# Two transformer blocks: 32-row score tiles, v spread by DMA, normalising on ScalarE, a row maximum subtracted on TensorE

## The chip, the cores and the metric

The kernel runs on one core of a Trainium2 chip. The metric is the device time of one launch in microseconds (us). Engines are called as in the profile: PE is TensorE, DVE is VectorE, ACT is ScalarE, POOL is GpSimd, SP is SyncE, which issues DMAs.

## The reference, cut to what matters

Two conditioned transformer blocks run one after the other on `x` of 32 sequences x 32 tokens x 128 features, all in float32. Each block, with a vector `c` per sequence:

```python
ada = silu(c) @ Wada + bada               # six vectors per sequence: shift, scale, gate, twice
h   = ln(x) * (1 + scale_msa) + shift_msa # ln: mean, variance, eps 1e-6, no weights
q, k, v = h @ Wq (+ bq), h @ Wk (+ bk), h @ Wv (+ bv)   # 16 heads of 8; biases in layer 1 only
A   = softmax(s * q @ k.T)                # 32 x 32 for each sequence and head; s = 1/8, 1/sqrt(8)
x   = x + gate_msa * ((A @ v) @ Wo + bo)
h2  = ln(x) * (1 + scale_mlp) + shift_mlp
x   = x + gate_mlp * (gelu(h2 @ W1 + b1) @ W2 + b2)     # 512 hidden in layer 0, 256 in layer 1
```

## The kernel before

The 1,024 tokens lie as 8 tiles of 128 tokens (4 sequences each), in 4 chunks `c` of two tiles (256 tokens). Every step of the computation is a step `(kind, layer, chunk, part)`, and `PLACES` gives each one a place in one common order. Every engine issues its own steps in that order (`run`, inside `two_blocks`), strictly in sequence, and waits on semaphores; so the order is written out by hand, and the change brings a new list of places.

A chunk passes through a layer like this.

- *Normalising.* DVE takes statistics (`stat` L512, `aggr` L517). POOL adds epsilon (L377) and takes the power -0.5 (L382). `hat` scales the tokens: DVE does it (L528), except the second one in layer 0, which POOL does (L397). PE transposes the two tiles (`turn_hat`, L668), DVE multiplies by the scale (`mod`, L540), POOL adds the shift (`shift`, L404).
- *Projections.* PE forms k and q with features on the partitions (L684) and v with tokens on the partitions (L694), in two PSUM banks `lin` in turn. ACT writes k four times, each time with a mask that keeps one head of four (`mask_k`, L427); q four times, each time with a mask that keeps one group of 32 features (`copy_q`, L437); and v in four pieces of 32 tokens, each into its own column block of `v_own` (`copy_v`, L451). The rest of `v_own` holds zeros, and a column of ones that yields the sums of the softmax.
- *Scores.* Four heads form a group, two groups a `pair`. For each pair PE runs 16 products (32 matmul instructions, since a float32 product is two): 32 q columns with all 128 rows against the four masked copies of k (L710). They fill one of two PSUM banks `scb`. DVE takes the row maximum over 32 keys (`max`, L549) and subtracts it into SBUF (`sub`, L554), ACT takes the exponential there (`exp`, L458), DVE transposes 32 x 32 blocks (`turn`, L562).
- *Product with v.* 32 products (64 instructions, L725), then on DVE a reciprocal of the sums (`inv`), a multiplication (`norm`) and a transpose (`fold`); in layer 1 `turn_rows` and `rows` reorder the result.
- *Rest.* `proj` (L746), `gate` (L611), `turn_gate` (L668), `res` (L620), then a second normalising, `ff1` (L757), `gelu` (L466), `ff2` (L765), `gate`, `turn_gate`, `res`. SP stores each chunk after its last `res`.

PSUM has eight banks: two `lin`, one `vecb` for each chunk, two `scb`. A bank's next writer waits for its last reader. ACT runs all exponentials of a layer before the layer's first gelu. `keep_busy` gives PE 34 products on zeros at the start.

## Time and profile before

| | us |
|---|---|
| median of 3 runs (105.36 to 107.33) | 105.72 |
| span of the profiled execution, first to last instruction | 104.2 |
| PE busy | 85.2 (82%) |
| DVE busy | 80.2 (77%) |
| ACT busy | 64.2 (62%) |
| POOL busy | 33.4 (32%) |

The profile is of one execution. A busy share is an average over stages that have different limits, so the stages are looked at one by one. Matmuls overlap, and PE's busy time counts the latency of a lone one in full. Float32 matmuls of 32 columns in the stationary operand run side by side at four column positions of the array, so 32 of them with a mean of 275 ns fit into about one microsecond.

### The profile page before, as it was taken

What the parts mean: (1) busy time and instruction counts of PE and PEld (TensorE: products, weight loads), DVE (VectorE), ACT (ScalarE), POOL (GpSimd) and SP (SyncE); (2) the same over time, 40 slices, a digit from 0 to 9 for tenths busy, and PEclk for the clock granted to TensorE, in tenths of its full rate; (3) what the DMA queues carried; (4) which work ended last, traced back from release to release, by engine and by line L of the source; (5) the groups of instructions that cost most, each with busy time, mean ns of one, the idle gap of its engine ahead of it and who ended that gap; (6) DMA issues with size and microseconds to landing.
All of it is one profiled execution on the core that took longest, in us unless ns stands there. A gap on an engine that the chain in (4) does not pass through costs nothing.

```text
span 104.2 us, 3370 instructions
## 1 busy us (share of the span) xinstructions
PE 85.2 (82%) x1330; PEld 65.0 (62%) x1330; DVE 80.2 (77%) x230; ACT 64.2 (62%) x142; POOL 33.4 (32%) x75
## 2 busy tenths in 40 slices
PE   6977899979688869999579998968795479669980
PEld 6967787657465555785357675955585346356650
DVE  5788927999999598598231497999999997978441
ACT  5100799998958973244888899998999500303510
POOL 7549540000053225778640202032000032545200
PEclk9999999999999999999999999999999966999999
DMA  2997000000000000000000000000000000000112
GB/s 63 363 293 301 28 9 0 0 6 0 6 0 3 6 0 6 0 0 3 0 0 0 6 0 0 6 0 0 9 6 0 6 0 0 0 0 0 57 50 101
DMA packets 2175, 3.47 MB, mean 33 GB/s; under 512 B 240, under 2 KB 1648, under 8 KB 2160
## 3 DMA queue, kind: packets, MB, share of 16 engines
q1 hardware_dynamic: 2016, 3.15, 8.8%
q8 instruction: 11, 0.18, 0.7%
q10 hardware_dynamic: 144, 0.11, 0.3%
q14 instruction: 4, 0.03, 0.1%
HBM read 2.73 MB, written 0.52 MB: 31 GB/s over the span
## 4 chain that ended last, share of the span: by engine, by line
PE 36%; DVE 33%; issue 12%; ACT 7%; POOL 7%; DMA 3%; POOLq 0%; DVEq 0%; ACTq 0%
PE vecb L765 9%; PE lin L757 8%; DVE row_max L549 7%; DVE probs_T L562 6%; PE vecb L668 6%; DVE probs L554 5%; POOL rstd L382 5%; ACT v_own L451 4%; PE scb L710 4%; DMA vec<-vectors_dram 3%; PE vecb L746 3%; DVE gated L611 3%; PE lin L684 2%; DVE x_tok L620 2%; DVE att L578 2%
## 5 line engine op out<-in xcount | busy, mean ns | idle before, releaser
L466 ACT ACTIVATE hidden<-lin,vec 128x256 f32<-128x256 f32 x24 | 10.9, 474 | 21.6 <-PE lin L757 21.6
L377 POOL TENSOR_SCALAR var_eps<-mean_var 128x2 f32<-128x2 f32 x16 | 3.6, 225 | 45.5 <-DVE mean_var L517 43.4
L710 PE MATMUL scb<-kT_mask,qT_group 128*32 128x128 f32 x512 | 16.8, 275 | 1.0 <-ACT kT_mask L427 0.6
L710 PEld LDWEIGHTS scb<-kT_mask,qT_group 128*32 128x32 f32 x512 | 13.4, 109 | 4.2 <-issue 2.2
L404 POOL TENSOR_TENSOR x_mod<-x_mod,ada 128x256 f32<-128x256 f32 x16 | 9.7, 614 | 15.3 <-DVE x_mod L540 15.3
L757 PE MATMUL lin<-x_mod,w 128*128 128x256 f32 x48 | 13.8, 400 | 0.7 <-ACT kT_mask L427 0.7
L451 ACT ACTIVATE v_own<-lin 32x256 f32<-32x256 f32 x32 | 12.6, 392 | 0.6 <-PE lin L694 0.3
L611 DVE SCALAR_TENSOR_TENSOR gated<-vecb,vec,ada 128x256 f32<-128x256 f32 x16 | 7.5, 472 | 5.9 <-PE vecb L765 5.5
L382 POOL TENSOR_TENSOR rstd<-var_eps,half_neg 128x2 f32<-128x2 f32 x16 | 11.6, 726 | 1.0
L549 DVE TENSOR_REDUCE row_max<-scb 128x16 f32<-128x512 f32 x16 | 10.7, 672 | 1.5 <-PE scb L710 1.5
L562 DVE STREAM_TRANSPOSE probs_T<-probs 128x512 f32<-128x512 f32 x16 | 11.0, 697 | 1.2 <-ACT probs L458 1.2
L765 PE MATMUL vecb<-hidden,w 128*128 128x256 f32 x48 | 11.6, 381 | 0.0
L458 ACT ACTIVATE probs<-probs 128x512 f32<-128x512 f32 x16 | 10.1, 645 | 2.3 <-DVE probs L554 2.0
L684 PE MATMUL lin<-x_mod,w 128*128 128x256 f32 x32 | 10.3, 412 | 1.1 <-ACT v_own L451 0.6
L528 DVE TENSOR_SCALAR x_hat<-x_tok,mean_var,rstd 128x128 f32<-128x128 f32 x24 | 7.7, 368 | 4.4 <-POOL rstd L382 4.3
L554 DVE TENSOR_TENSOR probs<-scb,row_max 128x512 f32<-128x512 f32 x16 | 10.6, 675 | 0.2
L427 ACT ACTIVATE kT_mask<-lin,vec 128x256 f32<-128x256 f32 x16 | 6.3, 497 | 7.0 <-PE lin L684 6.9
L725 PE MATMUL vecb<-v_own,probs_T 128*32 128x36 f32 x512 | 6.3, 201 | 4.3 <-issue 2.6
L757 PEld LDWEIGHTS lin<-x_mod,w 128*128 128x128 f32 x48 | 7.9, 189 | 3.1 <-ACT kT_mask L427 0.9
L668 PE MATMUL vecb<-vec,x_hat 128*128 128x128 f32 x32 | 6.5, 292 | 4.0 <-DVE x_hat L528 2.3
L765 PEld LDWEIGHTS vecb<-hidden,w 128*128 128x128 f32 x48 | 8.7, 190 | 1.2 <-issue 0.2
L725 PEld LDWEIGHTS vecb<-v_own,probs_T 128*32 128x32 f32 x512 | 5.6, 110 | 6.1 <-issue 6.1
(52 smaller groups left out, 137.6 us busy)
## 6 DMA issues: line engine op xcount, KB each, us to landing
w<-weights_dram SPq DMA_DIRECT2D x2, 384.0 KB, 5.2
w<-weights_dram SPq DMA_DIRECT2D x1, 576.0 KB, 6.1
x_tok<-x_dram SPq DMA_DIRECT2D x4, 128.0 KB, 3.5
out_dram<-x_tok SPq DMA_DIRECT2D x4, 128.0 KB, 1.7
w<-weights_dram SPq DMA_DIRECT2D x2, 192.0 KB, 5.2
w<-weights_dram SPq DMA_DIRECT2D x1, 320.0 KB, 7.0
vec<-vectors_dram ACTq DMA_DIRECT2D x1, 104.0 KB, 3.2
```

What stands on the lines that cost most here:

```text
L382: pool.tensor_tensor(rstd[:, c], var_eps[:, c], half_neg[:], ALU.pow).then_inc(rstd_ready, 1)
L451: last = act.activation(v_own[rows, c, :, :, b, 0:CH].rearrange("p t h c -> p (t h) c"), lin_bank(use)[rows, 0:CW].rearrange("p (n c) -> p ...
L466: act.activation(hidden[:, c, f], lin_bank(use)[:, 0:CW], GELU[layer], bias=column(B_FF1[layer] + f)).then_inc(lin_taken, 1)
L549: dve.tensor_reduce(row_max[:, c, pair], score_columns(layer, c, pair), AX_X, ALU.max).then_inc(max_ready, 1)
L554: dve.tensor_tensor(probs[:, c, pair].rearrange("p (n k) -> p n k", k=SEQ), score_columns(layer, c, pair), row_max[:, c, pair].unsqueeze(2 ...
L562: dve.transpose(probs_T[:, c, pair], probs[:, c, pair]).then_inc(probs_turned, 1)
L668: last = pe.transpose(dst[:, P * t:P * (t + 1)], src(t), ident)
L684: pe.matmul(dst[:, 0:CW], w[layer][:, at:at + P], x_mod[:, c], start=True, stop=True).then_inc(lin_ready, 1)
L710: last = pe.matmul(bank[QUAD * b:QUAD * (b + 1), cols], qT_group[:, c, PAIR * pair + i, seq], kT_mask[:, c, :, seq], start=True, stop=True)
L725: last = pe.matmul(dst[QUAD * g:QUAD * (g + 1), t, :, h, :], probs_T[:, c, g // PAIR, q], v_own[:, c, tile, HPG * g + h], start=True, stop ...
L757: pe.matmul(dst[:, 0:CW], w[layer][:, at:at + P], x_mod[:, c], start=True, stop=True).then_inc(lin_ready, 1)
L765: last = pe.matmul(dst[:, 0:CW], w[layer][:, at:at + P], hidden[:, c, f], start=f == 0, stop=f == FF[layer] - 1)
```

## The change

- *Scores in 32-row tiles.* q is written once (`copy`, into `plain_T`) and not masked by group. A score product takes only the 32 rows of its group, for q and for the masked k, so it uses a 32 x 32 position of the array. A pair's two groups write to two PSUM banks: a score buffer is now a slot of two banks, half filled, and there are two slots. The other four banks form one pool for all other products; a program gives each writer the bank whose reader comes first in the order.
- *v by DMA.* ACT writes v once, tokens on the partitions with its column of ones, into `v_tok`. SP then issues four DMAs of 32 partitions x 1,152 bytes, each into its own block of `v_own` (`move_v`); the product with v waits for them.
- *Normalising.* A third group in the statistics, of count zero, carries epsilon, so that the variance comes with it. POOL takes the power; DVE negates the mean (`neg`); POOL multiplies the two (`center`); ACT scales and shifts the tokens, both tiles, in all four normalisings (`hat`).
- *Row maximum.* For pair 0 of each chunk DVE's maximum is negated, PE adds it to the scores in PSUM with two identity products of 256 columns (`shifted`), and ACT's exponential reads PSUM. Pair 1 is subtracted by DVE as before.
- The places of all steps are new; the order of a chunk's pairs is 1, then 0. The masked operand stays k, the plain one q. The memsets of ones into `v_own` (four on POOL) become one into `v_tok`.

The core of the diff:

```diff
+            def move_v(layer, c, _):
+                sp.wait_ge(act_taken, act_nth("copy_v", layer, c))
+                for b in range(SEQ_PER_TILE):
+                    rows = slice(QUAD * b, QUAD * (b + 1))
+                    sp.dma_start(v_own[rows, c, b], v_tok[rows, c]).then_inc(v_moved[c], 16)
...
-                pool.tensor_scalar(var_eps[:, c], mean_var[:, c, :, 1], EPS, None, ALU.add).then_inc(var_ready, 1)
...
+                pool.tensor_tensor(rstd[:, c], mean_var[:, c, :, 1], half_neg[:], ALU.pow).then_inc(rstd_ready, 1)
+            def center(layer, c, part):
...
+                pool.tensor_tensor(mean_rstd[:, c], mean_neg[:, c], rstd[:, c], ALU.mult).then_inc(mean_ready, 1)
...
+            def hat(layer, c, part):
+                act.wait_ge(mean_ready, nth("center", layer, c, part))
+                for t in range(CT):
+                    last = act.activation(x_hat[:, c, t], x_tok[:, CT * c + t], ACT.Identity,
+                                          scale=rstd[:, c, t:t + 1], bias=mean_rstd[:, c, t:t + 1])
...
-                for g in range(GROUPS):
-                    last = act.activation(qT_group[:, c, g], lin_bank(use)[:, 0:CW], ACT.Identity,
-                                          scale=column(GROUP0 + g), bias=bq_mask[:, g:g + 1] if layer else 0.0)
+                act.activation(plain_T[:, c], bank_of("plain", layer, c)[:, 0:CW], ACT.Identity,
+                               bias=column(B_PLAIN) if layer else 0.0).then_inc(act_taken, 1)
...
+                if pair in ON_PE:
+                    act.wait_ge(shifted_ready, nth("shifted", layer, c, pair))
+                    act.activation(probs[:, c, pair].rearrange("p (i n) -> p i n", i=PAIR), slot_of(layer, c, pair),
+                                   ACT.Exp, scale=SCORE_SCALE[layer]).then_inc(probs_ready, 1)
...
+                pe.wait_ge(act_taken, max(act_nth("mask", layer, c), act_nth("copy", layer, c)))
...
+                        for i in range(PAIR):
+                            group = slice(QUAD * (PAIR * pair + i), QUAD * (PAIR * pair + i + 1))
+                            seq = slice(P * t + SEQ * b, P * t + SEQ * (b + 1))
+                            last = pe.matmul(dst[QUAD * b:QUAD * (b + 1), i, P * t:P * (t + 1)],
+                                             plain_T[group, c, seq], masked_T[group, c, :, seq],
+                                             start=t == 0, stop=True, skip_group_check=True)
...
+            def shifted(layer, c, pair):
+                pe.wait_ge(max_ready, nth("max", layer, c, pair))
+                dst = slot_of(layer, c, pair)
                 for i in range(PAIR):
+                    most = row_max[:, c, pair, CT * HPG * i:CT * HPG * (i + 1)]
+                    last = pe.matmul(dst[:, i], ident, most.unsqueeze(2).broadcast_to([P, CT * HPG, SEQ]),
+                                     start=False, stop=True, skip_group_check=True)
+                last.then_inc(shifted_ready, 1)
...
+                pe.wait_ge(v_moved[c], 16 * SEQ_PER_TILE * (layer + 1))
```

## Rows read from the trace of the kernel before

**Rows 1.** Windows by stage: us, then busy time and instructions of each engine, clock, DMA share, GB/s.
```profile
0.00:16.09 16.09, 13.44 (x107) 11.99 (x108) 10.89 (x42) 6.64 (x17) 9.79 (x23) 1.00 0.50 171
16.09:35.00 18.91, 16.12 (x449) 12.41 (x450) 18.45 (x38) 16.55 (x41) 2.80 (x7) 1.00 0.01 3
35.00:60.64 25.64, 22.63 (x202) 16.10 (x205) 15.00 (x54) 16.68 (x36) 12.44 (x29) 1.00 0.01 2
60.64:85.06 24.42, 19.09 (x523) 14.88 (x514) 23.55 (x58) 20.76 (x43) 3.08 (x6) 0.99 0.01 3
85.06:102.09 17.03, 13.94 (x62) 9.57 (x60) 12.34 (x42) 3.62 (x8) 5.30 (x10) 0.92 0.05 16
...
sum 104.20, PE 85.22 PEld 64.96 DVE 80.24 ACT 64.25 POOL 33.41; mean PE 14.20 PEld 10.83 DVE 13.37 ACT 10.71 POOL 5.57
```

**Rows 2.** The page's chain that ended last, by engine.
```profile
PE 36%; DVE 33%; issue 12%; ACT 7%; POOL 7%; DMA 3%; POOLq 0%; DVEq 0%; ACTq 0%
```

**Rows 3.** Timeline to the first maximum: start us, us, engine, line, what.
```profile
6.42 0.22 POOL L377 TENSOR_SCALAR var_eps<-mean_var 128x2 f32<-128x2 f32 x1 [1.51 <-issue]
...
6.72 0.71 POOL L382 TENSOR_TENSOR rstd<-var_eps,half_neg 128x2 f32<-128x2 f32 x1
...
11.17 1.57 ACT L427 ACTIVATE kT_mask<-lin,vec 128x256 f32<-128x256 f32 x4 [6.95 <-PE lin L684]
...
12.61 3.04 ACT L437 ACTIVATE qT_group<-lin,vec 128x256 f32<-128x256 f32 x8
...
14.94 1.08 PE L710 MATMUL scb<-kT_mask,qT_group 128*32 128x128 f32 x32
...
16.09 0.69 DVE L549 TENSOR_REDUCE row_max<-scb 128x16 f32<-128x512 f32 x1 [1.30 <-PE scb L710]
```

**Rows 4.** Groups by line on PE: busy us, mean ns of one, idle before and releaser.
```profile
L710 PE MATMUL scb<-kT_mask,qT_group 128*32 128x128 f32 x512 | 16.8, 275 | 1.0 <-ACT kT_mask L427 0.6 <-ACT qT_group L437 0.4
...
L765 PE MATMUL vecb<-hidden,w 128*128 128x256 f32 x48 | 11.6, 381 | 0.0
```

**Rows 5.** Timeline on PE: a product with v, an MLP's second product.
```profile
21.17 0.76 PE L725 MATMUL vecb<-v_own,probs_T 128*32 128x36 f32 x64 [0.15 <-issue]
...
41.19 1.89 PE L765 MATMUL vecb<-hidden,w 128*128 128x256 f32 x8
```

**Rows 6.** Groups by line on DVE.
```profile
L554 DVE TENSOR_TENSOR probs<-scb,row_max 128x512 f32<-128x512 f32 x16 | 10.6, 675 | 0.2
...
L528 DVE TENSOR_SCALAR x_hat<-x_tok,mean_var,rstd 128x128 f32<-128x128 f32 x24 | 7.7, 368 | 4.4 <-POOL rstd L382 4.3
...
L517 DVE BATCH_NORM_AGGREGATE mean_var<-stats 128x2 f32<-128x6 f32 x32 | 3.9, 163 | 0.4
```

**Rows 7.** Groups by line on ACT.
```profile
L451 ACT ACTIVATE v_own<-lin 32x256 f32<-32x256 f32 x32 | 12.6, 392 | 0.6 <-PE lin L694 0.3
...
L458 ACT ACTIVATE probs<-probs 128x512 f32<-128x512 f32 x16 | 10.1, 645 | 2.3 <-DVE probs L554 2.0
...
L437 ACT ACTIVATE qT_group<-lin,bq_mask,vec 128x256 f32<-128x256 f32 x16 | 7.7, 573 | 0.3 <-PE lin L684 0.3
...
L437 ACT ACTIVATE qT_group<-lin,vec 128x256 f32<-128x256 f32 x16 | 6.2, 520 | 0.0
```

**Rows 8.** Waits: who waited for whom, us in total, times, longest.
```profile
PE vecb L725 <- ACT v_own L451: 1.6, 3, 0.8
```

**Rows 9.** Timeline of SP's queue: one issue.
```profile
4.00 0.43 SPq L349 DMA_DIRECT2D w<-weights_dram  x1
```

**Rows 10.** The page's DMA issues: KB each, median us to landing.
```profile
w<-weights_dram SPq DMA_DIRECT2D x2, 384.0 KB, 5.2
...
out_dram<-x_tok SPq DMA_DIRECT2D x4, 128.0 KB, 1.7
```

**Rows 11.** Windows around the fall of the granted clock, columns as in the first group.
```profile
78.40:84.50 6.10, 3.10 (x196) 2.42 (x197) 5.93 (x17) 3.83 (x7) 0.93 (x2) 0.99 0.01 3
84.50:87.90 3.40, 3.33 (x10) 2.35 (x10) 2.79 (x10) 0.00 (x0) 0.36 (x1) 0.52 0.00 0
```

## What I predict, and how

> **What bounds the kernel now.** I first read the busy time by stage [rows 1]. I cut the span where the kind of work changes: to the first row maximum (16.09 us), then layer 0's attention, layer 0's MLP with the start of layer 1, layer 1's attention, layer 1's MLP, and the last store. VectorE (DVE) is the engine to watch. It is busy 18.45 of 18.91 us in the first attention stage and 23.55 of 24.42 in the second, and has its idle time in the middle (15.00 of 25.64) and at the end (12.34 of 17.03). TensorE (PE) leads only in the middle, 22.63 of 25.64. The chain of work that ended last [rows 2] says the same: PE 36%, DVE 33%, and neither alone. So an attention stage is worth what DVE sheds, the first stage is a chain of latencies, and the middle belongs to PE and to what PE waits for. I sum along DVE: first stage + DVE's work + DVE's idle time + tail.
>
> **The first stage.** Its chain is read from the timeline [rows 3]: POOL adds epsilon at 6.42 and starts the power at 6.72; later ACT makes the masked k copies from 11.17 and the q copies from 12.61 (8 in 3.04, so 0.38 each), the scores start at 14.94 and take 1.08, the maximum starts at 16.09.
> - Of chunk 0's four q copies one is left, as a 32-row tile picks its rows itself: 3 x 0.38 = 1.14 off.
> - The four copies end at 12.61 + 1.52 = 14.13, but PE reaches the scores only at 14.94, because products of layer 1's condition stand ahead in its order. The new order puts them behind: 0.8 off.
> - The score step gets 0.4 shorter (below).
> - Normalising: the epsilon step goes (0.30, since epsilon enters as a third group of statistics), `center` comes in between power and ACT (0.27, estimated as one more small POOL step of 0.22 and a handover of 0.05), and two ACT hats take 0.80 (below) for DVE's 2 x 0.32: +0.15 in all.
>
> Sum -1.14 - 0.8 - 0.4 + 0.15 = -2.2, of which I keep 2.1: the first maximum at 14.0. If the gap at PE stays it is 14.8; if POOL's shorter queue also lets the shift start earlier, 13.5.
>
> **The score steps.** One is 32 matmul instructions, now at four column positions with all 128 rows; there are 16 such steps [rows 4]. From 1.08 for the 32 of the first step [rows 3] at a mean of 275 ns, they start (1.08 - 0.275)/31 = 26 ns apart. With 32-row tiles there are eight positions (two row groups, each in its own bank). If row groups overlap as column groups do, the spacing is 13 ns, and a step takes 0.275 + 31 x 0.013 = 0.68, which is 0.40 less; if they don't, nothing is gained. Is an instruction every 13 ns possible? The product with v shows it: 64 in 0.76 [rows 5], 12 ns each with the last one's latency in it. I take 0.68, so 16 x 0.40 = 6.4 us off PE.
> The Trainium skill, "TensorE: Matmul & The Clock Gate", Part 1, speaks against this: a matmul never starts less than about 25 ns after the one before, however small. By that a step would stay at 1.08 and PE would shed nothing. The trace's 12 ns don't agree with it.
>
> **The identity product.** Two products of 256 columns against the identity, four instructions. The nearest rows are eight of 256 columns in the MLP, 1.89 us [rows 5] at 381 ns each [rows 4], so (1.89 - 0.38)/7 = 0.216 apart: 0.38 + 3 x 0.216 = 1.03 us a step, 8 steps, so 8.2 us are added to PE. It replaces the subtraction of one pair in two on DVE: 8 x 0.665 = 5.3 off DVE [rows 6]. The step costs PE between 4 x 0.216 = 0.86, hidden behind other products, and 1.03 + 0.67 with a full wait for the maximum. That wait stands in PE's queue, for DVE's maximum; behind it stand the next chunk's products and scores, and for those DVE waits next. The new order puts the other pair's scores ahead of it and lets DVE subtract that pair meanwhile, which covers most of it. PE in all: 85.2 - 6.4 + 8.2 = 87.0.
>
> **ScalarE.** q copies: 32 become 8, 13.9 to about 3.5 (the v row's 0.39 has the same columns and no pointer operand). v copies: 32 of 0.392 become 8, 12.6 to 3.2 [rows 7]; I take 128 rows to cost what 32 do, as a q copy of 128 rows costs 0.52 with a scale operand that the v copy doesn't have. Hats come in: 32 of 128 columns with two pointer operands. The nearest row is a q copy of layer 1, 256 columns with two such operands: 0.573 alone, 7.7/16 = 0.481 apart. A column costs about (0.645 - 0.392)/256 = 1.0 ns by the exp and the v row; 128 fewer take 0.13 off: 0.45 alone, 0.35 apart, 0.80 a pair, 16 pairs = 12.8. ACT in all: 64.25 - 10.4 - 9.4 + 12.8 = 57.3, well under DVE's sum, so it doesn't become the bound. ACT's two functions keep their order (all exp of a layer, then all gelu), so no table load is added.
> The Trainium skill, "ScalarE: Activation LUTs", Rules for kernel authors, would leave such a scale-and-add on VectorE. [...] The rows agree as far as latency goes, 0.80 a pair against 0.64, but DVE is the full engine here [rows 1], which the rule leaves out.
>
> **VectorE after the first maximum.** Its busy time in the four stages behind 16.09 is 69.34 of 86.00 [rows 1]. Off: 5.3 of subtraction and layer 1's 16 hats, 16 x 0.32 = 5.1 (7.7 us for 24 [rows 6]); layer 0's second ones were on POOL. On: `neg`, 12 behind the first maximum, between the 0.163 of a small aggregate [rows 6] and the 0.22 of POOL's epsilon step [rows 3], which has the same size; like the former it is a small step on DVE, so 0.16, 1.9 in all (2.6 at most). Two `ada` and two `mod` of layer 0's late chunks move behind the first maximum; four small steps, which I put at a hat's 0.32 each, 1.3 together. That gives 69.34 - 5.3 - 5.1 + 1.9 + 1.3 = 62.1.
> Its idle time was 86.00 - 69.34 = 16.66, 10.64 of it in the middle stage. There ACT's copies stood in PE's way: PE waited 1.6 us for v copies alone [rows 8]. I take 1.5 of that as won and 0.8 as lost to the new waits, so 16.0 (bounds: nothing won and the whole 0.67 lost at each of eight identity steps, 22; a further third of the middle's idle time won, 12.5).
>
> **v by DMA.** One ACT copy (0.39), four issues on SP's queue at 0.43 [rows 9] and a landing of 1.7, that of a 128 KB store [rows 10]: 0.39 + 1.7 + 1.7 = 3.8 us for today's 4 x 0.39 = 1.6. A landing like that of the loads, 5.2 [rows 10], is the upper bound: 7.3. The cover is what stands between the v copy and its use: score steps, two maxima, a subtraction, an exp and two transposes, 0.68 + 2 x 0.67 + 0.67 + 0.65 + 2 x 0.69 = 4.7 for the first chunk of a layer, a further chunk's work for the others. So it is hidden, by 0.9 where it is tightest; without that cover each layer's first chunk pays up to 2.6. SP's loads are issued ahead of it and its stores behind it, long after; none is delayed. POOL loses its epsilon steps, hats and four memsets; it is no bound and this counts as nothing. The common pool of four banks in place of six and the two-bank score slots cost nothing where the order keeps the reader ahead of the next writer; otherwise they fall under the second rival.
>
> **Sum.** 14.0 + 62.1 + 16.0 + 2.1 (the tail, 104.20 - 102.09 [rows 1]) = 94.2 us against the span of 104.20. The median of the runs, 105.72, is 1.5 above that span; the same 1.5 on top gives **95.7 us**.
>
> **Rivals.**
> - *PE becomes the bound.* Its 87.0 us in a span of 94.2 would be 92% busy, where the stage in which it led shows 88% [rows 1]. At that share: 87.0 / 0.88 = 98.9, with 1.5 100.4. For it: the identity product's wait and the smaller bank pool. Against: much of the busy time is the latency of lone steps, which vanishes back to back (eight in 1.89 at 0.38 each).
> - *The tiles do nothing*: row groups don't overlap, so PE has 93.4. At 92% 101.5 + 1.5 = 103, at 88% 107.6. Against it stands that column groups do overlap. The 25 ns that the Trainium skill gives in "TensorE: Matmul & The Clock Gate", Part 1, would end here too.
> - *v lands late*: 2.6 in each layer, less when chunks reorder around it, 98.5.
> - *Slower than before: the tiles run one after another.* Each instruction then takes the time of its columns, 0.216 for 256 and 0.108 for 128: 0.275 + 31 x 0.108 = 3.6 a step, 2.5 x 16 = 40 us more, 130 us and above. It decides from where PE's sum passes what fits in 104.2 at 94%, 98: that is a step of (98 - 85.2 + 16.8 - 8.2)/16 = 1.3 us. Against it: today's 32 overlap at 26 ns.
> - *The clock.* PE's granted clock is 0.52 from 84.5 to 87.9, after a stretch with PE busy 3.10 of 6.10 us [rows 11]; 0.52 is the level of 1.2 GHz. The stages ahead of it held 0.99 to 1.00 [rows 1]. The new order has the same lull behind layer 1's last scores; one more stretch like it costs half of its 3.33 busy us, 1.7, and lies within the range.
>
> **How the numbers follow.** Forecast 0.57; PE bound 0.20 (0.03 of it above 103.6); tiles without effect 0.10 (half above 103.6); v late 0.06; one after another 0.07. Likeliest: 95.7. For the low end the middle stage's idle time falls by a further third (3.5) and the first maximum comes at 13.5: 91.5. The high end takes in PE as the bound and most of what tiles without effect cost at 92%: 102. Left out are 0.07 + 0.08 + 0.03 below. About 2% is what a measurement tells from no change: faster 0.57 + 0.17 + 0.05 + 0.06 = 0.85, within 2% 0.08, slower 0.07.
>
> **What would show it.** First maximum near 14.0; a score step near 0.68; an identity step near 1.0, with little PE wait for the maximum; hats near 0.45; 32 fewer instructions each of q and v on ACT, less the eight that stay; DVE's total near 70 and its idle time behind the first maximum near 16; v landing before PE asks for it. It is wrong if a score step is over 1 us, if PE's idle time is spent waiting for `row_max` or the v transfers, or if DVE's idle time grows by what its work shrinks.

## The result, and the profile after

The changed kernel takes **100.09 us** (median of 4 runs, 99.38 to 100.8), the kernel before 106.12 beside it (median of 4): a ratio of 0.951, 95% interval 0.9466 to 0.9555. That is 5.6 us below the median of before shown with the prediction and 6.0 below the one beside it, about 5.2 by the ratio, where I forecast 10.0. From the ratios, and from the medians of the experiments, executions over 1.5% above the fastest of their kernel are left out, so medians and ratios need not agree to the last digit. The profiled execution has a span of 98.4 against 104.2, forecast 94.2.

The stages stand here with bounds that are events in both kernels, so that they can be compared: first row maximum, last `turn` of layer 0, first maximum of layer 1, last `turn` of layer 1, last residual. First the windows of the kernel before, then those of the changed one (us, then busy time and instructions of PE, PEld, DVE, ACT, POOL, then clock, DMA share, GB/s).

```profile
0.00:16.09 16.09, 13.44 (x107) 11.99 (x108) 10.89 (x42) 6.64 (x17) 9.79 (x23) 1.00 0.50 171
16.09:36.93 20.84, 17.40 (x454) 13.02 (x454) 19.36 (x40) 18.42 (x44) 2.80 (x7) 1.00 0.01 3
36.93:60.64 23.71, 21.34 (x196) 15.49 (x200) 14.09 (x52) 14.81 (x33) 12.44 (x29) 1.00 0.01 2
60.64:81.83 21.19, 16.98 (x454) 13.30 (x444) 20.32 (x46) 20.28 (x43) 2.15 (x4) 1.00 0.01 3
81.83:102.09 20.26, 16.05 (x130) 11.15 (x130) 15.57 (x54) 4.10 (x9) 6.23 (x12) 0.92 0.05 15
```

```profile
0.00:14.67 14.67, 11.95 (x120) 10.85 (x127) 7.18 (x35) 6.25 (x16) 7.12 (x18) 1.00 0.57 186
14.67:36.58 21.91, 19.76 (x479) 14.41 (x464) 19.66 (x48) 14.60 (x33) 3.64 (x7) 1.00 0.12 31
36.58:53.65 17.07, 16.09 (x191) 12.64 (x197) 9.94 (x37) 11.76 (x29) 5.99 (x12) 1.00 0.01 2
53.65:79.72 26.07, 21.94 (x492) 16.75 (x478) 21.88 (x57) 17.75 (x36) 5.14 (x10) 1.00 0.10 26
79.72:96.24 16.52, 12.27 (x118) 8.52 (x118) 11.18 (x40) 6.37 (x15) 4.54 (x9) 1.00 0.05 17
96.24:98.40 2.16, 0.00 (x0) 0.00 (x0) 0.00 (x0) 0.00 (x0) 0.00 (x0) 0.98 0.36 121
...
sum 98.40, PE 82.02 PEld 63.17 DVE 69.83 ACT 56.72 POOL 26.43; mean PE 13.67 PEld 10.53 DVE 11.64 ACT 9.45 POOL 4.40
```

By stage the time changed by -1.4, +1.1, -6.6, +4.9 and -3.7 us, and the last store by nothing. So the two attention stages, in which DVE had been the full engine, did not shrink, and neither did DVE's busy time in them (19.36 to 19.66 and 20.32 to 21.88). The stages don't hold the same work in both kernels: the new order has moved work of layer 0's MLP beside layer 1's attention (PE there 16.98 to 21.94), and the gain shows in the middle and at the end. DVE's busy time behind the first maximum came down to 62.65, as forecast; but in layer 1's attention DVE now has 26.07 - 21.88 = 4.2 us of idle time, where it had 0.9.

What DVE waits for is in the view of waits (engine, line, what it waited for: us in total, times, longest), of the kernel before and then of the changed one.

```profile
...
DVE x_hat L528 <- POOL rstd L382: 4.3, 6, 1.8
DVE x_tok L620 <- PE vecb L668: 2.7, 5, 0.7
DVE x_mod L540 <- PE vecb L668: 2.1, 5, 0.6
DVE row_max L549 <- PE scb L710: 1.5, 2, 1.3
```

```profile
DVE row_max L514 <- PE slot L665: 6.4, 6, 3.3
...
DVE x_mod L506 <- PE work L620: 4.1, 6, 1.3
...
DVE sum_inv L535 <- PE work L690: 1.4, 2, 1.2
...
DVE x_tok L575 <- PE work L620: 1.0, 3, 0.5
```

The 4.3 us for POOL's power are gone, since ACT takes the hats. Instead the waits for PE's scores grew (1.5 to 6.4; 1.3 and 3.3 of them lie ahead of the first maximum), those for the transposes ahead of `mod` (2.1 to 4.1) and those for the products with v (to 1.4), while the wait of `res` (`x_tok`) fell from 2.7 to 1.0. The chain that ended last, by engine, answers to [rows 2]; PE went from 36% to 51%, DVE from 33% to 20%, ACT from 7% to 18%:

```profile
PE 51%; DVE 20%; ACT 18%; issue 4%; POOL 3%; POOLq 1%
```

The groups by line of the changed kernel answer to [rows 4, 6, 7] (busy us, mean ns of one, idle before and releaser), and its DMA issue of v to [rows 10].

```profile
L665 PE MATMUL slot<-masked_T,plain_T 32*32 32x128 f32 x512 | 9.9, 273 | 1.7 <-ACT probs L437 1.6
...
L676 PE MATMUL slot<-row_max,vec 128*128 128x256 f32 x32 | 8.8, 392 | 0.6 <-issue 0.4 <-DVE row_max L514 0.2
```

```profile
L410 ACT ACTIVATE x_hat<-x_tok,mean_rstd,rstd 128x128 f32<-128x128 f32 x32 | 14.0, 487 | 10.5 <-POOL mean_rstd L385 10.5
```

```profile
v_own<-v_tok SPq DMA_DIRECT2D x32, 36.0 KB, 1.9
```

Each of these is near what I had worked out. Score products went from 16.8 us busy to 9.9, and a step of 32 takes 0.67 in the timeline where it took 1.08 [rows 3]. The identity steps are 8.8 us. The whole rest of the document is about why terms that were right gave a sum that was not.

### The profile page after: what moved, and what is told of

Read it like the earlier page. It is cut to its first block, busy times and chain, and to the rows that moved or that the text cites. A ratio compares the mean times of both kernels' runs of the same rounds, so it can differ in the third digit from the quotient of the medians.

```text
span 98.4 us, 3356 instructions
## 1 busy us (share of the span) xinstructions
PE 82.0 (83%) x1362; PEld 63.2 (64%) x1362; DVE 69.8 (71%) x215; ACT 56.7 (58%) x126; POOL 26.4 (27%) x56
## 4 chain that ended last, share of the span: by engine, by line
PE 51%; DVE 20%; ACT 18%; issue 4%; POOL 3%; POOLq 1%
PE slot L665 10%; ACT masked_T L418 7%; PE work L636 6%; PE slot L602 6%; PE work L620 5%; PE slot L676 5%; PE work L722 5%; ACT x_hat L410 4%; PE work L730 4%; DVE probs_T L527 3%; PE work L690 3%; PE work L711 3%; PE work L612 3%; PE work L646 2%; POOL rstd L379 2%
## 5 line engine op out<-in xcount | busy, mean ns | idle before, releaser
L410 ACT ACTIVATE x_hat<-x_tok,mean_rstd,rstd 128x128 f32<-128x128 f32 x32 | 14.0, 487 | 10.5 <-POOL mean_rstd L385 10.5
L379 POOL TENSOR_TENSOR rstd<-mean_var,half_neg 128x2 f32<-128x2 f32 x16 | 11.2, 700 | 26.2 <-DVE mean_var L497 26.0
L514 DVE TENSOR_REDUCE row_max<-slot 128x16 f32<-128x512 f32 x16 | 10.7, 682 | 6.4 <-PE slot L665 6.4
L446 ACT ACTIVATE hidden<-work,vec 128x256 f32<-128x256 f32 x24 | 10.5, 471 | 7.7 <-PE work L722 7.6
L722 PE MATMUL work<-x_mod,w 128*128 128x256 f32 x48 | 13.2, 387 | 0.9 <-POOL x_mod L390 0.8
L730 PE MATMUL work<-hidden,w 128*128 128x256 f32 x48 | 11.8, 385 | 0.3 <-ACT hidden L446 0.3
L665 PE MATMUL slot<-masked_T,plain_T 32*32 32x128 f32 x512 | 9.9, 273 | 1.7 <-ACT probs L437 1.6
L636 PE MATMUL work<-x_mod,w 128*128 128x256 f32 x32 | 9.5, 398 | 1.3 <-ACT masked_T L418 1.3
L722 PEld LDWEIGHTS work<-x_mod,w 128*128 128x128 f32 x48 | 8.3, 190 | 3.1 <-issue 1.9
L730 PEld LDWEIGHTS work<-hidden,w 128*128 128x128 f32 x48 | 8.7, 190 | 1.8 <-issue 0.5
L676 PE MATMUL slot<-row_max,vec 128*128 128x256 f32 x32 | 8.8, 392 | 0.6 <-issue 0.4
```

Of the source, the lines that this page charges most:

```text
L379: pool.tensor_tensor(rstd[:, c], mean_var[:, c, :, 1], half_neg[:], ALU.pow).then_inc(rstd_ready, 1)
L410: last = act.activation(x_hat[:, c, t], x_tok[:, CT * c + t], ACT.Identity, scale=rstd[:, c, t:t + 1], bias=mean_rstd[:, c, t:t + 1])
L514: dve.tensor_reduce(row_max[:, c, pair].rearrange("p (i n) -> p i n", i=PAIR), score_columns(layer, c, pair), AX_X, ALU.max, negate=pair i ...
L636: pe.matmul(dst[:, 0:CW], w[layer][:, at:at + P], x_mod[:, c], start=True, stop=True).then_inc(lin_ready, 1)
L665: last = pe.matmul(dst[QUAD * b:QUAD * (b + 1), i, P * t:P * (t + 1)], plain_T[group, c, seq], masked_T[group, c, :, seq], start=t == 0, s ...
L676: last = pe.matmul(dst[:, i], ident, most.unsqueeze(2).broadcast_to([P, CT * HPG, SEQ]), start=False, stop=True, skip_group_check=True)
```

## The experiments

All medians but the first stand beside runs of the kernel before on the same chip (medians 105.26 to 105.63); the ratio is to those. Busy times are of the profiled execution, whose own time stands beside them: where it is well above the median, PE's products took longer in a part of it.

| kernel | median us | ratio, 95% interval | profiled execution us | PE, DVE, ACT busy us |
|---|---|---|---|---|
| changed | 100.09 | 0.951 [0.9466, 0.9555] | 100.17 | 82.0, 69.8, 56.7 |
| four ACT copies of v | 106.96 | 1.0165 [1.0103, 1.0226] | 108.92 | 86.9, 70.3, 65.9 |
| 128-row score products | 106.35 | 1.0107 [1.0039, 1.0175] | 105.67 | 87.8, 70.4, 56.9 |
| hats on DVE | 100.92 | 0.9567 [0.9497, 0.9637] | 102.81 | 85.2, 75.3, 44.7 |
| three pool banks | 107.39 | 1.0189 [1.0124, 1.0254] | 112.28 | 90.3, 70.4, 57.3 |
| first `neg` early | 99.18 | 0.9389 [0.9339, 0.9438] | 101.62 | 84.9, 69.8, 56.8 |
| DVE subtracts both pairs | 103.23 | 0.9799 [0.9732, 0.9866] | 103.74 | 80.1, 73.7, 57.4 |
| the same, zeros ahead of the scores | 106.54 | 1.0085 [1.004, 1.013] | 106.31 | 84.6, 74.2, 57.3 |
| a spare subtraction on DVE | 100.72 | 0.9592 [0.9507, 0.9677] | 100.27 | 81.1, 73.9, 57.0 |
| no subtraction for the first pair | 100.26 | 0.9505 [0.9437, 0.9572] | 100.43 | 79.0, 69.5, 56.8 |
| identity in bfloat16 | 99.14 | 0.937 [0.9303, 0.9438] | 99.46 | 80.2, 69.5, 57.1 |
| the same for both pairs | 98.22 | 0.933 [0.9275, 0.9384] | 98.42 | 79.7, 65.6, 56.4 |
| identity in bfloat16, `neg` early | 96.6 | 0.9174 [0.9095, 0.9253] | 99.24 | 79.6, 69.6, 57.0 |

Six more, with products of zeros in gaps, stand in their section.

### The parts undone, one at a time

**v by four ACT copies**, as before, with no DMA: in place of the one copy into `v_tok`.

```diff
+                for b in range(SEQ_PER_TILE):
+                    rows = slice(QUAD * b, QUAD * (b + 1))
+                    last = act.activation(v_own[rows, c, b, :, :, 0:CH].rearrange("p t h c -> p (t h) c"),
+                                          bank_of("v", layer, c)[rows, 0:CW].rearrange("p (n c) -> p n c", c=CH),
+                                          ACT.Identity)
```

> The DMA spreading of v undone, all else kept: ACT writes v in four pieces into its blocks, 24 more ACT instructions of 0.39 = 9.5 us, no transfers. Theory Q: slower by 1 to 4 us, 101 to 104, because v's PSUM bank is held for 1.6 instead of 0.4 us and PE waits for banks. Theory D: within 1 us of 100.1, since ACT is far from full.

Measured: 106.96 us, 6.9 above the changed kernel and slower than the kernel before. This one term, for which I had put down 1.5 us of idle time won, is worth as much in this order as any other part. ACT is busy 9 us longer, and a pool bank stays held through four copies in place of one. That the held bank is what costs it I argue only from the bank test below; ACT's longer queue is a rival that I didn't test. PE's granted clock has a part in it too: 0.984 on the mean in the two executions that the median is of, and at 0.50 from 66.4 to 73.2 and from 83.5 to 86.9 us in the profiled one.

**Score products over all 128 rows**, in the new slots and with all else as it is.

```diff
-                                             plain_T[group, c, seq], masked_T[group, c, :, seq],
+                                             plain_T[:, c, seq], masked_T[:, c, :, seq],
```

> The score products use all 128 rows again, with q still copied once, so groups are mixed and the scores are not those of the reference; nothing else changes. A score step should go from 0.67 to about 1.08, PE's work grows by 16 x 0.41 = 6.6 us. Theory Q: slower by 4 to 6.6, 104 to 107. Theory D: slower by 0 to 2, 100 to 102.

Measured: 106.35 us, 6.3 above the changed kernel, with DVE's and ACT's work as they were and PE's 5.8 higher. The group of score products and DVE's wait for it, in this kernel:

```profile
L665 PE MATMUL slot<-masked_T,plain_T 128*32 128x128 f32 x512 | 17.0, 276 | 1.7 <-ACT probs L437 1.6
```

```profile
DVE row_max L514 <- PE slot L665: 10.2, 9, 3.7
```

17.0 us is near the 16.8 of the kernel before [rows 4]; so the row groups run side by side, and the tiles alone give the 0.40 us a step that I had worked out. DVE's wait for the scores is 10.2 in place of 6.4. What PE adds in a score step, the kernel pays in full here.

**Hats back on DVE**, from POOL's power alone; `neg` and `center` go.

```diff
-                    last = act.activation(x_hat[:, c, t], x_tok[:, CT * c + t], ACT.Identity,
-                                          scale=rstd[:, c, t:t + 1], bias=mean_rstd[:, c, t:t + 1])
+                    last = dve.tensor_scalar(x_hat[:, c, t], x_tok[:, CT * c + t], mean_var[:, c, t, 0:1],
+                                             rstd[:, c, t:t + 1], ALU.subtract, ALU.mult)
```

> The normalising on ScalarE undone, all else kept: DVE scales the tokens (32 of 0.32 = 10.3 us on, 16 negations of 0.18 = 2.8 off), POOL's multiplication of mean and rstd goes, ACT sheds 14.0. Theory Q: little change, 99 to 101.5, because DVE has room while it waits for PE and the chain gets 0.2 to 0.4 shorter per normalising. Theory D: slower by about 7.5, 107.

Measured: 100.92 us; DVE does 5.5 us more, ACT 12.0 less, and the kernel takes 0.8 more, with intervals that overlap. So a microsecond of DVE's work is worth no more than about 0.2 here. This is where a sum along DVE first breaks.

**Three pool banks in place of four.**

```diff
-BANKS = 4
+BANKS = 3
```

> Three banks instead of four in the common pool, all else kept. If PE's waits for banks matter (theory Q in its sharper form: banks held by ACT's copies stop PE), slower by 4 to 10, 104 to 110. If the pool is roomy, within 1 us of 100.1.

Measured: 107.39 us, 7.3 above, with the same work on DVE and ACT. So the pool is tight. That a bank which is held longer stops PE in the same way, as its steps run strictly in order, is argued from this.

**The first `neg` ahead of layer 0's first `ada`** on DVE, a change of one place (two expectations further down call this `ada` the second).

```diff
-        "neg": {0: (6.11, 7.09, 8.74, 8.82), 1: (26.91, 32.73, 37.3, 41.16)},
+        "neg": {0: (5.8, 7.09, 8.74, 8.82), 1: (26.91, 32.73, 37.3, 41.16)},
```

> One place changed: DVE negates the first chunk's mean ahead of the condition's vectors and not behind them. If DVE's order is what made the first maximum later than forecast (14.67 instead of 14.0), it comes 0.5 to 1.1 earlier and the time falls by as much, 99 to 99.6. If the first stage is set by the weights' arrival, nothing changes.

Measured: 99.18 us, 0.9 less. The timeline of the changed kernel shows what `neg` stands behind (start us, us, engine, line, what, in brackets the idle time before it and its releaser):

```profile
5.42 0.70 POOL L379 TENSOR_TENSOR rstd<-mean_var,half_neg 128x2 f32<-128x2 f32 x1 [2.37 <-DVE mean_var L497]
...
6.81 0.26 DVE L480 TENSOR_TENSOR ada<-work,b_ada 128x96 f32<-128x96 f32 x1 [1.55 <-PE work L612]
6.99 0.16 DVE L501 TENSOR_SCALAR mean_neg<-mean_var 128x2 f32<-128x2 f32 x1
...
7.23 0.19 POOL L385 TENSOR_TENSOR mean_rstd<-mean_neg,rstd 128x2 f32<-128x2 f32 x1 [1.11 <-DVE mean_neg L501]
7.52 0.88 ACT L410 ACTIVATE x_hat<-x_tok,mean_rstd,rstd 128x128 f32<-128x128 f32 x2 [3.94 <-POOL mean_rstd L385]
7.93 0.26 DVE L480 TENSOR_TENSOR ada<-work,b_ada 128x96 f32<-128x96 f32 x1 [0.40 <-PE work L612]
...
8.54 0.41 PE L620 MATMUL work<-vec,x_hat 128*128 128x128 f32 x2 [0.65 <-ACT x_hat L410]
...
9.25 0.39 DVE L497 BATCH_NORM_AGGREGATE mean_var<-stats 128x2 f32<-128x9 f32 x4
...
9.55 0.38 DVE L506 TENSOR_TENSOR x_mod<-work,ada 128x256 f32<-128x256 f32 x1
...
14.67 0.69 DVE L514 TENSOR_REDUCE row_max<-slot 128x16 f32<-128x512 f32 x1 [3.27 <-PE slot L665]
```

The power is done at 6.12, but `neg`, 0.16 us of work, stands in DVE's queue behind an `ada` that waits 1.55 us for PE. POOL loses 1.11 us on it and chunk 0's hats start at 7.52. With `neg` moved they start at 6.51:

```profile
6.51 0.88 ACT L410 ACTIVATE x_hat<-x_tok,mean_rstd,rstd 128x128 f32<-128x128 f32 x2 [2.98 <-POOL mean_rstd L385]
```

That the first maximum comes earlier by it, as I had expected, is not shown, and the traces speak against it. PE has transposed chunk 0's tiles by 8.95, but `mod` starts only at 9.55, without a wait before it: statistics of other chunks stand ahead of it in DVE's queue, behind the second `ada` at 7.93. From that `ada` to the first maximum it is 6.74 us here, and with `neg` early it is 6.74 too (7.86 to 14.60, in the kernel with the identity in bfloat16 and `neg` early, whose hats start at 6.63). The profiled execution in which the hats start at 6.51 has its first maximum at 16.67: the first six instructions of the condition's products take 1.33 us, and the next six as well, where the changed kernel has 0.87 and 0.75. Where the 0.9 us come from stays open. The first maximum alone stands between 13.61 and 15.03 us in the profiled executions of the changed kernel and of the eight others that have its first stage.

### The identity step: work shed, clock lost

**DVE subtracts both pairs**, the identity step undone.

```diff
-ON_PE = (0,)
+ON_PE = ()
...
-        "shifted": {0: (14.8, 19.23, 24.71, 29.02)},
-        "sub": {1: (14.43, 18.85, 23.14, 29.56)},
+        "sub": {0: (14.8, 19.23, 24.71, 29.02), 1: (14.43, 18.85, 23.14, 29.56)},
```

> The identity step undone, all else kept: DVE subtracts both pairs, the second subtraction at the place the identity step had. DVE gains 8 subtractions of 0.67 = 5.4 us, PE loses 8 steps of 1.1 = 8.8 us. Theory Q (PE's queue sets the time behind the first maximum, and DVE's idle time is a wait for PE): faster than 100.1, about 96 to 98, DVE's waits for PE shrink. Theory D (DVE's work sets the time, my forecast's sum, and the idle time came from elsewhere): slower by most of 5.4, about 104.

Measured: 103.23 us, 3.1 above the changed kernel. It looks like the 5.3 us of DVE's work, but the clock has a part in it: from 73 to 83 us PE's granted clock is 0.50, the level of 1.2 GHz, which the changed kernel doesn't show in its profiled execution before the last store. It is at 0.50 for 3.4 us from 18.3 too. From the first maximum to layer 1's first this kernel takes 39.72 us (13.97 to 53.69) against 38.98 (14.67 to 53.65), although half of the subtractions are done by then; from there to the last residual it takes 44.95 against 42.59, and its last store ends 3.3 behind that against 2.2.

**The same, with zeros ahead of each chunk's first scores**, in the slot that the scores will fill.

```diff
+                if pair == 1 and (layer, c) != (0, 0):
+                    for i in range(PAIR):
+                        for t in range(CT):
+                            pe.matmul(dst[:, i, P * t:P * (t + 1)], idle[:], idle[:], start=True, stop=True)
```

> As the run before in which DVE subtracts both pairs (103.2), but PE gets work back that nobody waits for: products of zeros, as many columns as an identity step has, ahead of each chunk's first scores (7 times). Theory C (that run was slow because PE, with less to do, fell to half clock in some stretches): granted clock near 1.00 throughout and 100 to 101.5. Theory D (its 5.4 us of subtraction lie on DVE's path): 103 to 105 at full clock.

Measured: 106.54 us. The zeros stand right ahead of the scores, and the clock still fell, to 0.56 from 80 to 87 us. They stood in the wrong place, so this said nothing on the clock.

**A spare subtraction on DVE**, of the same size as the one removed, with the identity step kept; it reads weights and the row maximum, and nothing waits for it.

```diff
+                if pair in ON_PE:
+                    dve.wait_ge(w_ada_in[0], 16)
+                    dve.tensor_tensor(spare[:].rearrange("p (i n k) -> p i n k", i=PAIR, k=SEQ),
+                                      w[0][:, 0:PAIR * CW].rearrange("p (i n k) -> p i n k", i=PAIR, k=SEQ),
+                                      row_max[:, c, pair].rearrange("p (i n) -> p i n", i=PAIR).unsqueeze(3).broadcast_to(
+                                          [P, PAIR, CT * HPG, SEQ]),
+                                      ALU.subtract).then_inc(sub_ready, 1)
+                    return
```

> The changed kernel with its identity products kept, and one more subtraction of 128x512 on VectorE into a spare tile where the chunk's first pair was subtracted before; nothing waits for that result, so it is VectorE's 8 x 0.67 = 5.3 us alone, with PE's work (82.0) and so its clock as they are. Theory 'subtraction on the path' (undoing the identity step cost 3 us because VectorE's 5.3 us stand in front of what PE waits for): 102 to 103.5 again, DVE near 75, granted clock 1.00 throughout. Theory 'clock' (it cost 3 us because PE, with 8.8 us less to do, was granted half the clock for 10 us of layer 1's attention): under 1 us, as for the hats put back on VectorE, so 100.1 to 101.1.

Measured: 100.72 us, 0.6 above the changed kernel (intervals overlap), at a clock of 1.00. Eight of them are 5.4 us on DVE. In the profiled executions the time behind the first maximum is 84.8 us (13.61 to 98.4) against 83.7. So that work, back on DVE, doesn't cost 3.1 us but 0.6 to 1.1.

**No subtraction at all for the first pair.**

```diff
-                    act.wait_ge(shifted_ready, nth("shifted", layer, c, pair))
+                    act.wait_ge(max_ready, nth("max", layer, c, pair))
...
             def shifted(layer, c, pair):
+                return
```

> The changed kernel in which no maximum is subtracted for a chunk's first pair, neither by PE nor by VectorE (exp reads the scores as they are; the maximum is still taken, and softmax comes out the same as long as exp doesn't overflow). PE sheds 8.2 to 8.8 us of identity products, VectorE's work stays at 69.8. Theory Q (PE's queue passes on what it sheds one to one): 92 to 93.5, granted clock near 1.00. Theory 'clock' (with that much less to do PE falls to half the clock in layer 1's attention, wherever the subtraction is done): a stretch at 0.5 from about 71 to 81 us, PE's busy time down by only 2 to 4, and 97 to 99.5.

Measured: 100.26 us. PE is rid of 8.8 us of products, DVE of nothing, and nothing is won. Here too the clock falls, to 0.50 from 29.0 to 32.4 and from 73.4 to 80.2 us. Windows of the changed kernel, then of this one:

```profile
70.00:73.00 3.00, 1.83 (x68) 1.33 (x68) 1.78 (x7) 1.72 (x5) 0.21 (x1) 1.00 0.09 21
73.00:74.00 1.00, 0.97 (x64) 0.90 (x64) 0.72 (x3) 0.54 (x2) 0.69 (x2) 1.00 0.15 37
74.00:80.00 6.00, 4.76 (x112) 3.29 (x104) 5.57 (x14) 3.23 (x6) 0.61 (x1) 1.00 0.07 18
```

```profile
70.00:73.00 3.00, 1.99 (x68) 1.09 (x51) 3.00 (x11) 1.51 (x3) 0.89 (x2) 1.00 0.24 57
73.00:74.00 1.00, 0.44 (x3) 0.20 (x2) 1.00 (x3) 0.41 (x1) 0.00 (x0) 0.69 0.01 1
74.00:80.00 6.00, 5.54 (x136) 4.20 (x137) 4.66 (x15) 2.94 (x5) 0.92 (x2) 0.50 0.02 4
```

Ahead of the fall PE was busy 1.99 of 3.00 us and then 0.44 of 1.00, with waits for ACT's exponential and DVE's rows; then it is busy 5.54 of 6.00 us at half the clock. The Trainium skill, "TensorE: Matmul & The Clock Gate", Part 1, tells of kernels in which waits between groups of products set PE back to half rate; the granted clock of 0.50 here agrees.

**Zeros where PE stands idle.** To separate the clock from all other waits, products of zeros go into a bank that PE holds already, while it waits for the operand. Their number is a table of steps.

```diff
+                for _ in range(FILL.get((kind, layer, c, part), 0)):
+                    pe.matmul(work[n][:, 0:P], idle[:], idle[:], start=True, stop=True)
                 return work[n]
```

> The kernel without any subtraction for a chunk's first pair (100.26) plus 26 products of zeros on PE in layer 1's attention, of 128 columns and about 0.11 us each, put into a bank that PE holds already while it waits for the operand: 9 ahead of chunk 3's plain product, 17 ahead of chunk 1's rows, projection and second transposes and chunk 0's first MLP product. They fit into 3.2 us in which PE stood idle. Theory 'clock': granted clock 1.00 from 70 to 82 us, the MLP's product, the two products with v and the second MLP product there go from 2.04 + 2.15 + 1.63 back to about 1.10 + 1.53 + 1.11, and the time comes down by 1.5 to 2.2: 98.0 to 98.8. Rival 'other waits': the clock is restored and the time stays within 0.5 of 100.26, as DVE and ACT set those steps. If the clock falls all the same, the zeros don't settle it.

> The kernel with the identity step undone (VectorE subtracts both pairs, 103.23) plus 29 products of zeros at such places in layer 1's attention. Theory 'clock' (the stretch at half clock from 72.9 to 83.1 us is what makes it 3 us slower than the changed kernel): clock 1.00 there, 100.0 to 101.0, the same as the changed kernel with a spare subtraction (100.99). Rival 'subtraction on the path': clock restored, still 102.3 to 103.3.

> Both pairs by identity products in bfloat16 (98.22) plus 17 products of zeros in layer 1's attention. There the clock was at half only from 72.9 to 76.1 us. Theory 'clock': 1.00 throughout, and 0.4 to 0.9 less: 97.3 to 97.8. Rival 'other waits': 98.0 to 98.5.

> The one before with chunk 0's neg moved ahead of layer 0's second ada on VectorE, which alone gave 0.9: 96.4 to 97.0 by theory 'clock', ratio near 0.915; 97.1 to 97.6 if the zeros give nothing.

Measured: 100.14 us (0.952 [0.9464, 0.9576]), 103.51 (0.9832 [0.9764, 0.99]), 99.25 (0.9446 [0.9383, 0.9508]) and 99.0 (0.9399 [0.9344, 0.9453]): the first three no faster than the same kernels without zeros (the fourth was not run without them), and two of them above even the range put down for the rival of other waits. But the size of the zeros was wrong. A float32 product is two instructions, and the first one's timeline shows 18 instructions in 2.17 us where I had counted 9 of 0.11. The 26 products took 5.8 us (52 instructions at that pace); chunk 0's first MLP product, which starts at 75.12 without zeros, started at 77.24, 0.35 of it owed to a later layer 1's first maximum. The clock was 1.00 from 70 to 82 us, and what it gave, the zeros took. So I cut them to the gaps.

> The kernel without any subtraction for a chunk's first pair (100.26) with 10 products of zeros (2.2 us) in the idle gaps of layer 1's attention: 4 ahead of chunk 3's plain product (gap 1.14), 1 ahead of chunk 1's rows (0.34), 2 of its projection (0.67), 2 of its second transposes (0.65), 1 ahead of chunk 0's first MLP product (0.36). If the clock stays whole, theory 'clock' expects the stretch from that MLP product to chunk 2's rows to take the 3.5 us that the kernel with 26 products showed instead of 5.5, and the start of it no later than 75.3: 98.0 to 99.0. Rival 'other waits': 99.8 to 100.5. If the clock falls, it stays near 100.3 and neither is told apart.

> The kernel with the identity step undone (103.23) and 13 products of zeros (2.9 us) in its gaps: 2 ahead of chunk 0's projection (gap 0.49), 4 of chunk 3's plain product (1.14), 2 of chunk 1's projection (0.67), 1 of its second transposes (0.24), 4 ahead of chunk 0's first MLP product (0.96). Theory 'clock': whole from 70 to 84 us, and 100.3 to 101.5. Rival 'subtraction on the path': clock whole, 102.6 to 103.4.

Measured: 97.98 us (0.9295 [0.9224, 0.9365]) without a subtraction, 2.3 less than without zeros (over all six executions 98.5, 1.8 less); 100.75 (0.9574 [0.9524, 0.9625]) with DVE's subtraction, 2.5 less. Twenty instructions of zeros, 2.2 us of work for nothing, make the kernel faster. The windows of the kernel without a subtraction, with its zeros, answer to the two fences above:

```profile
70.00:73.00 3.00, 2.48 (x75) 1.85 (x72) 2.93 (x11) 1.24 (x3) 0.90 (x2) 1.00 0.17 42
73.00:74.00 1.00, 0.83 (x5) 0.58 (x6) 1.00 (x3) 0.60 (x2) 0.00 (x0) 1.00 0.18 45
74.00:80.00 6.00, 5.13 (x148) 3.79 (x146) 5.97 (x18) 3.36 (x6) 1.51 (x3) 1.00 0.02 4
```

And the timeline on PE of the steps behind, first without zeros, then with them:

```profile
75.12 2.04 PE L723 MATMUL work<-x_mod,w 128*128 128x256 f32 x4 [0.36 <-POOL x_mod L390]
77.09 2.15 PE L691 MATMUL work<-v_own,probs_T 128*32 128x36 f32 x128
79.17 1.63 PE L731 MATMUL work<-hidden,w 128*128 128x256 f32 x4
80.64 0.38 PE L700 MATMUL work<-vec,att_T 128*128 128x128 f32 x2
```

```profile
75.69 1.13 PE L726 MATMUL work<-x_mod,w 128*128 128x256 f32 x4 [0.36 <-POOL x_mod L391]
76.75 0.77 PE L694 MATMUL work<-v_own,probs_T 128*32 128x36 f32 x64
77.77 0.76 PE L694 MATMUL work<-v_own,probs_T 128*32 128x36 f32 x64 [0.25 <-issue]
78.47 1.13 PE L734 MATMUL work<-hidden,w 128*128 128x256 f32 x4
79.43 0.38 PE L703 MATMUL work<-vec,att_T 128*128 128x128 f32 x2
```

The stretch from the MLP product to the next transposes takes 3.7 us in place of 5.5. From layer 1's first maximum to the last residual it is 1.8 us in all (43.2 to 41.4); 1.05 of them are left at that residual in the profiled executions (95.18 against 94.13), as layer 1 had begun later. Their spans differ by 2.4, as the last store ends 3.4 us behind that residual in the one and 2.1 in the other; I tested nothing on that. Zeros don't make the clock safe: in three of the six executions its mean was 0.965, 0.948 and 0.931, and they took 98.97 to 100.51; in the other three it was 0.982 and they took 97.34 to 98.03.

With DVE's subtraction it is much the same: from layer 1's first maximum to the last residual the zeros take 1.6 us off (44.95 to 43.3), and the last store, 3.3 us without them and 2.1 with them, again makes up the rest of what the spans differ by.

What the identity step is worth is best read from kernels whose clock is whole in layer 1's attention: 100.09 with it, 100.75 with DVE's subtraction and zeros, 97.98 without either and with zeros. The two with zeros still have 3.4 us at 0.50 near 18 us, a mean clock of 0.98. Against DVE's subtraction the step's 0.7 can't be told from nothing by the intervals. Of the 3.1 us that it seemed to save, 2.5 went with the zeros: at least 1.6 by PE's clock, which the step had kept up by being work on PE; the last store's 1.2 stay unexplained.

### A shorter identity step

**Maximum and identity in bfloat16**, so that a product is one instruction; then **both pairs** this way; then one pair with **`neg` early**.

```diff
-                    most = row_max[:, c, pair, CT * HPG * i:CT * HPG * (i + 1)]
-                    last = pe.matmul(dst[:, i], ident, most.unsqueeze(2).broadcast_to([P, CT * HPG, SEQ]),
+                    most = row_max_h[:, c, pair, CT * HPG * i:CT * HPG * (i + 1)]
+                    last = pe.matmul(dst[:, i], ident_h[:], most.unsqueeze(2).broadcast_to([P, CT * HPG, SEQ]),
```

> The changed kernel with the row maximum and the identity in bfloat16 for the identity products, so that a step takes a quarter of the passes: about 0.45 instead of 1.03 us, 8 x 0.6 = 5 us less on PE, DVE's and ACT's work unchanged (the maximum is rounded, but the same for all keys of a row). Theory Q (PE's queue sets the time): 95 to 97.5 if the clock stays; theory C: stretches at half clock appear as PE has less to do, and the time stays at 98 to 102.

> Both pairs of each chunk get their maximum subtracted by an identity product, in bfloat16 (a step about 0.41 on PE, from 3.3 us for 8 where one pair had it, against 1.03 to 1.10 in fp32). PE: 80.2 + 3.3 = 83.5; VectorE: 69.5 - 5.3 = 64.2. Theory Q: PE's 1.5 more than in the changed kernel less what shorter steps save, so 99 to 100.5, no better than one pair in bfloat16 (99.14). Theory D (VectorE's sum sets the time): 95 to 96.5.

> The changed kernel with the identity product in bfloat16 and chunk 0's neg moved ahead of layer 0's second ada on VectorE. Alone they came to 99.14 and 99.19 against 100.09. If both act where theory Q puts them (the start, and the middle stage), they add up: 98.2 to 98.5, ratio near 0.93. If both were the same gain (whatever comes earlier is given back by the half clock in layer 1's attention): 99.0 to 99.3.

Measured: 99.14, 98.22 and 96.6 us (the third 98.6 over all six executions). The step takes about 0.4 (8 of them 3.3 us) where the float32 one takes 1.03. In the first, the clock was 0.56 from 72 to 79 us, and its four executions say what that costs: three with a mean clock of 0.965 took 99.12 to 99.46, the one with 0.998 took 98.03. The second lies between my two theories for it, 0.8 below the one's range and 1.7 above the other's: DVE is rid of 4 us more, and PE pays 2.5 for it. But the 0.9 us that it has over the first go with the clock: the second's execution at 1.00 took 98.19, the first's at 0.998 98.03. The same holds for `neg`: at a mean clock of 0.965 the third took 99.24 and the first 99.12 to 99.46, at 0.998 97.97 and 98.03. The third beats both only in the two executions in which the clock stayed at 1.00, 96.48 and 96.71; in the four others, at 0.946 to 0.998, it took 97.97 to 100.57. Its ratio, 0.917, goes with the former.

## Why the prediction was wrong in its size

The forecast said faster; the predicted size was 10.0 us, and 5.2 to 6.0 came. That the time lies inside the range is owed to the rival of PE, which the high end took in, and not to the sum. By its own steps:

- **First stage, 14.0 against 14.67: within what the start varies by.** I had counted `neg` only behind the first maximum, 12 of 16, and chunk 0's does hold up the hats. But no run shows that it moves the first maximum, which stands between 13.61 and 15.03 with the same first stage. The score step came as worked out. Of PE's gap of 0.8, 0.4 is left (the q copy ends at 13.49, the scores start at 13.90), since a projection of the next chunk stands ahead of them and not only the condition's products.
- **Score steps: right.** 0.68 forecast, 0.67 measured: 32 instructions start (0.67 - 0.273) / 31 = 13 ns apart. So "the tiles do nothing" and "one after another" fall. The Trainium skill's 25 ns between starts ("TensorE: Matmul & The Clock Gate", Part 1) is not what the trace shows for 32-row tiles. The Trainium skill, the same page, Part 3 ("Packing small matmuls"), has tiles start about 4 ns apart, which the trace's 13 ns don't reach either.
- **Identity steps: right in size, 1.03, and wrong in worth.** I counted 5.3 us off DVE at full value. With the clock whole in layer 1's attention the step saves 0.7 against DVE's subtraction, which the intervals don't tell from nothing.
- **Hats: right in size** (0.88 a pair, 0.80 forecast, ACT in all 56.7 against 57.3) **and wrong in worth**: 5.1 us off DVE, 0.8 off the time. The Trainium skill, "ScalarE: Activation LUTs", Rules for kernel authors, would have left them on VectorE; in this order that was 0.8 slower, within the intervals.
- **v by DMA: hidden, as forecast** (landing 1.9 against 1.7; the product with v doesn't wait for it). Its worth was missed: undoing it costs 6.9 us, and I had 1.5.
- **DVE's work behind the first maximum: right**, 62.65 against 62.1. **DVE's idle time: the step that failed.** I carried it over, 16.66 less 1.5 plus 0.8, as 16.0; it is 81.57 - 62.65 = 18.9, and the waits that grew are those for PE's scores, for the transposes ahead of `mod` and for the products with v. These 2.9, the first stage's 0.7, 0.55 of work, 0.06 of the tail and 0.2 outside the span are the 4.4 us between 95.7 and 100.09.

The sum itself was the mistake. It treats DVE's idle time as a fixed block beside DVE's work, and so takes each microsecond that DVE sheds off the end. That holds where DVE is always the one waited for. The spare subtraction and the hats show 5.4 and 5.5 us of DVE's work moving the time by 0.6 to 1.1 and by 0.8. Of my signs of being wrong, the third came in part: DVE's work behind the first maximum shrank by 6.7 us (69.34 to 62.65) and its idle time grew by 2.3. The others did not: a score step is 0.67, and PE waits 0.2 us for `row_max`. The busy share of 18.45 in 18.91 us [rows 1] had persuaded me; but a full engine in a stage still has slack if what it hands over isn't used at once.

**The rival "PE becomes the bound"** gave 98.9 for the span and 100.4, and 98.4 and 100.09 were measured. Its number fits, its working doesn't. PE's busy time is 82.0 in 98.4, so 83% and not 88%, and with 8.8 us of products gone and 2.2 of zeros put in the time falls by 2.1. What holds is narrower: PE's queue is in order, and what stands in it ahead of the scores is paid in full (5.8 us of work for 6.3 us of time), and the bank pool, which the prediction meant to put under this rival, is tight (7.3 us for one bank), while elsewhere ACT holds PE up through banks and slots. In layer 1's attention of the changed kernel PE waits at three places for ACT, by the timeline:

```profile
61.48 0.70 PE L636 MATMUL work<-x_mod,w 128*128 128x256 f32 x2 [0.95 <-ACT masked_T L418]
...
70.42 0.77 PE L690 MATMUL work<-v_own,probs_T 128*32 128x36 f32 x64 [1.14 <-ACT masked_T L418]
...
73.03 1.14 PE L665 MATMUL slot<-masked_T,plain_T 32*32 32x128 f32 x64 [0.78 <-ACT probs L437]
```

**The clock** stood among the rivals as one more stretch like that of [rows 11], worth 1.7. In the changed kernel's profiled execution it didn't come: 1.00 in every stage up to the last store. It came in the profiled execution of each kernel that shed or shortened the identity step and had no zeros in the gaps, and with zeros 2.3 and 2.5 us came back. It came, too, where the step was kept, with four ACT copies of v and with three banks.

The parts undone one by one cost 6.9, 6.3, 3.1 and 0.8, 17 us in all, and the change brought 5 to 6. A likely reason is that each was undone in an order and a bank pool made for the whole; I have not tried a part alone in the order of the kernel before, so what each is worth there stays open.

## What to carry to other kernels

Before you take work off the fullest engine, ask in the chain of waits who uses its results at once; put the same work back as a spare instruction that nobody waits for, and the price of a microsecond there is measured rather than assumed. In a kernel whose engines issue in a fixed order, look for banks whose reader is late. Before you name a step of the start as the cause of a gain, follow it to an event that ends the stage: hats that came 0.9 us earlier (6.63 against 7.52) left the first maximum where it was (14.60 against 14.67). When PE has been given less to do and the time doesn't follow, compare the granted clock by window before looking for a new wait.

## What the runs showed of the hardware that I had not expected

- Work on PE that computes nothing can shorten a kernel: 2.2 us of products of zeros in gaps gave 2.3 us back (1.8 over all executions), 2.9 us gave 2.5, with the granted clock at 1.00 in layer 1's attention where it had been 0.50 for 7 to 10 us; 5.8 us of them gave nothing.
- Executions of one kernel differ in whether the clock falls: the bfloat16 identity with `neg` early took 96.48 to 100.57 us in six executions, with mean granted clocks from 1.00 to 0.946.
- A small product's price depends on its type and not only on its columns: an identity step of 512 columns took 1.03 us in float32 (four instructions) and about 0.4 in bfloat16 (two).
